# Sixteen-head attention of a four-stage transformer kernel: three bfloat16 parts of keys and queries become two float32r parts, on half of the array's rows each

## What was changed

Keys and queries are written as two float32r parts: ScalarE copies the product to float32r (high), VectorE subtracts it from the product (low). A head's stack has three products (high·high, low·high, high·low), 48 rows, and two rows for the maximum, 50 in all. Even heads stand on rows 0 to 49, odd heads on rows 64 to 113. The maximum job reads the same stacks, their first 48 rows; `kh` and `qh` are gone. Score products read 50 rows where they read 99. A maximum job's last piece has 66 columns where it had 65. The parts in DRAM are 4 bytes wide, two of them; `xn` and `xnT` have one buffer.

```diff
@@ project @@
-        parts = {"k": st.sb("kp", [P, PB, 3, KC, KEYS], BF16), "q": st.sb("qp", [P, PB, 3, KC, S], BF16)}
+        parts = {"k": st.sb("kp", [P, PB, 2, KC, KEYS], F32R), "q": st.sb("qp", [P, PB, 2, KC, S], F32R)}
...
-                    def subtract1(c):
-                        what, m, a, n = chunks[c]
-                        dve.wait_ge(first, b * NCH + c + 1)
-                        nc.vector.tensor_tensor(rest[:, (NCH * s + c) % RING, 0:n], ps_c[:, (NCH * s + c) % RING, 0:n],
-                                                out_of(what, s, 0, m, a, n), ALU.subtract).then_inc(left, 1)
-
-                    def subtract2(c):
+                    def low_part(c):
                         what, m, a, n = chunks[c]
-                        dve.wait_ge(second, b * NCH + c + 1)
-                        nc.vector.tensor_tensor(out_of(what, s, 2, m, a, n), rest[:, (NCH * s + c) % RING, 0:n],
-                                                out_of(what, s, 1, m, a, n), ALU.subtract).then_inc(third, 1)
+                        dve.wait_ge(high, b * NCH + c + 1)
+                        nc.vector.tensor_tensor(out_of(what, s, 1, m, a, n), ps_c[:, (NCH * s + c) % RING, 0:n],
+                                                out_of(what, s, 0, m, a, n), ALU.subtract).then_inc(low, 1)
@@ attend_heads @@
-Q_PART = [0, 1, 0, 1, 2, 0]
-K_PART = [0, 0, 1, 1, 0, 2]
+Q_PART = [0, 1, 0]
+K_PART = [0, 0, 1]
 TERMS = DH * len(Q_PART)
-STACK = TERMS + 3
-MAX_PARTS = 4
-MAX_ROWS = DH * MAX_PARTS
+STACK = TERMS + 2
+HALF = P // 2
...
-    REST = KEYS % MSPAN
+    REST = KEYS % MSPAN + KEYS % 2
...
-        ks, qs = st.sb("ks", [STACK, SLOTS, HG, KEYS], BF16), st.sb("qs", [STACK, SLOTS, HG, S], BF16)
-        kh, qh = st.sb("kh", [P, SLOTS, HG // 2, KEYS], BF16), st.sb("qh", [P, SLOTS, HG // 2, S], BF16)
+        ks, qs = st.sb("ks", [P, SLOTS, HG // 2, KEYS], F32R), st.sb("qs", [P, SLOTS, HG // 2, S], F32R)
...
                     for q, to, w in [(x, x * REST, REST) for x in range(QT)] if q is None else [(q, 0, MSPAN)]:
-                        nc.tensor.matmul(ps_m[:, n % MBANKS, 0, to:to + w], qs[0:MAX_ROWS, g, 2 * p, q * P:q * P + P],
-                                         ks[0:MAX_ROWS, g, 2 * p, a:a + w], start=True, stop=True)
-                        ins = nc.tensor.matmul(ps_m[:, n % MBANKS, 1, to:to + w],
-                                               qh[MAX_ROWS:2 * MAX_ROWS, g, p, q * P:q * P + P],
-                                               kh[MAX_ROWS:2 * MAX_ROWS, g, p, a:a + w], start=True, stop=True)
+                        for h in range(2):
+                            rows = slice(h * HALF, h * HALF + TERMS)
+                            ins = nc.tensor.matmul(ps_m[:, n % MBANKS, h, to:to + w], qs[rows, g, p, q * P:q * P + P],
+                                                   ks[rows, g, p, a:a + w], start=True, stop=True)
...
-                    nc.tensor.matmul(ps_s[0:r, score_slot(u, n), :], ks[:, g, j, kt * P:kt * P + r], qs[:, g, j, :],
+                    rows = slice(j % 2 * HALF, j % 2 * HALF + STACK)
+                    nc.tensor.matmul(ps_s[0:r, score_slot(u, n), :], ks[rows, g, j // 2, kt * P:kt * P + r], qs[rows, g, j // 2, :],
                                      start=True, stop=True).then_inc(s_mm, 1)
```

More of the change, by code:

```diff
@@ L14 @@
 F32 = mybir.dt.float32
+F32R = mybir.dt.float32r
 BF16 = mybir.dt.bfloat16
@@ L126, in project @@
         turned, xnT_ready = sem("pj_turned"), sem("pj_xnT")
-        mm, first, left, second, third = (sem(f"pj_{n}") for n in ("mm", "part1", "rest", "part2", "part3"))
+        mm, high, low = (sem(f"pj_{n}") for n in ("mm", "high", "low"))
         v_mm, v_out, stored = sem("pj_v_mm"), sem("pj_v_out"), [sem("pj_stored0"), sem("pj_stored1")]
         v_clear = sem("pj_v_clear")
-        NSTORE = 3 + 3 + 1
+        NSTORE = 2 + 2 + 1
         def out_of(parts_of, s, part, m, a, n):
@@ L163, in parts_out @@
                     def parts_out(n):
-                        for part in range(3):
+                        for part in range(2):
                             sp.dma_start(t[n + "_dram"][b, part].rearrange("(m p) n -> p m n", p=P),
-                                         parts[n][:, s, part, :, :]).then_inc(stored[s], 16)
-                    sp.wait_ge(third, b * NCH + NKC)
+                                         parts[n][:, s, part, :, :].bitcast(F32)).then_inc(stored[s], 16)
+                    sp.wait_ge(low, RING + b * NCH + NKC)
                     parts_out("k")
@@ L176, in step @@
                         sp.dma_start(ctx[:, s, :, :], t["ctxT_in"][b + PB]).then_inc(ctx_in[s], 16)
-                    sp.wait_ge(third, (b + 1) * NCH)
+                    sp.wait_ge(low, RING + (b + 1) * NCH)
                     parts_out("q")
@@ L205, in step @@
                             pe.wait_ge(ctx_in[s], i * 16 + 16)
-                        pe.wait_ge(left, b * NCH + c + 1)
+                        pe.wait_ge(low, b * NCH + c + 1)
                         for k in range(KC):
@@ L231, in step @@
                     for c, (what, m, a, n) in list(enumerate(chunks))[NKC:]:
[L232 removed]
+                        pe.wait_ge(low, b * NCH + c + 1)
                         for k in range(KC):
                             ins = nc.tensor.matmul(ps_c[:, (NCH * s + c) % RING, 0:n], w["wq"][:, k, m * P:m * P + P],
[L235 removed]
+                                                   xnT[:, k, :], start=k == 0, stop=k == KC - 1)
                         ins.then_inc(mm, 1)
@@ L254, in step, with high_part @@
                 def step(b, i, s, ahead):
-                    def part1(c):
+                    def high_part(c):
                         what, m, a, n = chunks[c]
@@ L258, in part1 @@
                         nc.scalar.activation(out_of(what, s, 0, m, a, n), ps_c[:, (NCH * s + c) % RING, 0:n],
-                                             ACT.Copy).then_inc(first, 1)
-                    def part2(c):
-                        what, m, a, n = chunks[c]
-                        act.wait_ge(left, b * NCH + c + 1 + RING)
-                        nc.scalar.activation(out_of(what, s, 1, m, a, n), rest[:, (NCH * s + c) % RING, 0:n],
-                                             ACT.Copy).then_inc(second, 1)
+                                             ACT.Copy).then_inc(high, 1)
                     act.wait_ge(stored[s], i * 16 * NSTORE + 1)
                     for c in range(NKC):
[L270 to L273, removed]
+                        high_part(c)
                     for kt in range(KT):
@@ L294, in _, with norms @@
                 nc.vector.memset(v[:, :, :, KT - 1, :], 0.0).then_inc(v_clear, 1)
-                dve.sem_inc(left, RING)
+                dve.sem_inc(low, RING)
                 dve.sem_inc(xnT_ready, 1)
                 dve.wait_ge(x_first, 16)
-                def norms(b, s):
-                    norm_tiles(nc, dve, Own(dve, own, b, 3), lambda q: t["x_tile"](b * QT + q), lambda q: xn[:, s, q, :],
+                def norms(b):
+                    norm_tiles(nc, dve, Own(dve, own, b, 3), lambda q: t["x_tile"](b * QT + q), lambda q: xn[:, q, :],
@@ L316, in step @@
                     for c in range(NKC):
[L317 to L320, removed]
+                        low_part(c)
                     dve.wait_ge(turned, b + 1)
-                    nc.vector.tensor_copy(xnT[:, s, :, :], ps_t[:, :, :]).then_inc(xnT_ready, 1)
+                    nc.vector.tensor_copy(xnT[:, :, :], ps_t[:, :, :]).then_inc(xnT_ready, 1)
                     if ahead:
@@ L324, in step @@
                         dve.wait_ge(x_rest, 16)
-                        norms(b + 1, 1 - s)
+                        norms(b + 1)
                     for c in range(NKC, NCH):
[L327 to L332, removed]
+                        low_part(c)
+                norms(0)
                 steps(dve, step)
-Q_PART = [0, 1, 0, 1, 2, 0]
-K_PART = [0, 0, 1, 1, 0, 2]
+Q_PART = [0, 1, 0]
@@ L355, in attend_heads @@
     MSPAN = 512
-    NFULL, REST = KEYS // MSPAN, KEYS % MSPAN
+    NFULL = KEYS // MSPAN
+    REST = KEYS % MSPAN + KEYS % 2
     NM = NFULL + 1
@@ L361, in attend_heads @@
     UNITS = B * G
-    NLOAD = 2 * len(Q_PART) + 2 * MAX_PARTS
+    NLOAD = 2 * 2 * len(Q_PART)
     INVERT_IN, INVERT_AT = 3, (14, 16, 18)
@@ L370, in attend_heads @@
     TURN_BEHIND = TURN_AT * HG
+    MROWS = HG // 2 * QT
+    MIN = 16 * 4
     def jobs_at(kt):
@@ L391, in attend_heads @@
         full = {n: st.sb(n + "f", [P, KC, D]) for n in "qkv"}
-        pmax, nmax = st.sb("pmax", [P, HG, QT, NM]), st.sb("nmax", [P, HG * QT])
-        mfull, mrest, mpart = st.sb("mfull", [HG * QT, P]), st.sb("mrest", [HG * QT, P]), st.sb("mpart", [HG * QT, 3, P], BF16)
+        pmax, nmax = st.sb("pmax", [P, 2, HG // 2, QT, NM]), st.sb("nmax", [P, HG * QT])
+        mfull, mpart = st.sb("mfull", [HG * QT, P]), st.sb("mpart", [HG * QT, 2, P], F32R)
```

(64 more changed lines are left out.)

11 lines of the change are left out of this document (4 added, 7 removed).

## The computation

```python
x = x + tanh(g_xattn[0]) * L0_xattn(ctx_1024, ctx_1024, layernorm(x), Wv, Wk, Wq, Wo, bo)   # the change is here
x = x + tanh(g_ffn[0]) * L0_ffn(layernorm(x), ...)      # 4 experts, top 1
x = x + tanh(g_xattn[1]) * L1_xattn(layernorm(x), ...)  # one head of 256
x = x + tanh(g_ffn[1]) * L1_ffn(x, ...)                 # memory of 4096 keys

def L0_xattn(values, keys, query, Wv, Wk, Wq, Wo, bo):  # x (8, 512, 256), ctx (8, 1601, 256)
    v, k, q = (values @ Wv.T), (keys @ Wk.T), (query @ Wq.T)      # 16 heads of 16
    energy = einsum('nqhd,nkhd->nhqk', q, k)
    attn = softmax(energy / sqrt(256), axis=3)
    return einsum('nhql,nlhd->nqhd', attn, v).reshape(N, -1, 256) @ Wo.T + bo
```

## The kernel as it stood

| | |
|---|---|
| time, median of 3 runs | 3437.7 us (3435.01 to 3442.34) |
| span of the profiled execution | 3438.2 us |
| busy over the span | TensorE 3287.8 us (96%), VectorE 2488.4 (72%), ScalarE 1598.3 (46%), GpSimd 461.0 (13%) |
| costliest lines of the first attention | L725 VectorE, maxima, 944.6 us; L662 ScalarE, exponentials, 895.2 us; L577 TensorE, scores, 513.8 us; L585 TensorE, values, 445.5 us; L551 and L553 TensorE, maximum products, 272.2 and 272.5 us |
| DMA | 257.27 MB, mean 75 GB/s |

### One profiled run, no edit

One profiled execution on the slowest core, in us unless ns is written; L12 is line 12 of the kernel. 1 busy time (PEld: TensorE's weight loads), 2 busy tenths in 40 slices (PEclk: granted clock), 3 DMA queues, 4 the chain that ended last, 5 costly groups with the idle time before them and its releaser, 6 DMA issues. The chain is left out here.

```text
span 3438.2 us, 61170 instructions
## 1 busy us (share of the span) xinstructions
PE 3287.8 (96%) x21500; PEld 1950.4 (57%) x21500; DVE 2488.4 (72%) x5515; ACT 1598.3 (46%) x2880; POOL 461.0 (13%) x538
## 2 busy tenths in 40 slices
PE   9988999999999999769979999969999999999999
PEld 5652222222222222458854444548898898888988
DVE  5556989898989888340026565478888888888885
ACT  5534888888888888412214344322222222222221
POOL 0022111111111101030015242200000000000000
PEclk9986999999999999879989999979999999999999
DMA  7686667576666661232112221130000000000000
GB/s 279 243 242 87 103 98 108 96 108 99 103 102 102 94 81 30 74 139 94 37 59 68 78 82 63 44 131 12 13 10 11 13 11 13 10 11 13 11 13 7
DMA packets 148301, 257.27 MB, mean 75 GB/s; under 512 B 23848, under 2 KB 99472, under 8 KB 147536
## 3 DMA queue, kind: packets, MB, share of 16 engines
q1 hardware_dynamic: 132752, 218.29, 30.0%
q0 software_dynamic: 10288, 31.21, 2.7%
q10 hardware_dynamic: 5008, 5.00, 0.5%
HBM read 170.38 MB, written 83.64 MB: 74 GB/s over the span
## 5 line engine op out<-in xcount | busy, mean ns | idle before, releaser
L725 DVE TENSOR_REDUCE at_pmax<-at_psm 128x2 f32<-128x1024 f32 (+1 forms) x832 | 944.6, 1178 | 135.5 <-PE at_psm L553 130.7
L662 ACT ACTIVATE ring<-at_pss 128x512 f32<-128x512 f32 (+1 forms) x1664 | 895.2, 595 | 207.7 <-PE at_pss L577 204.4
L577 PE MATMUL at_pss<-at_qs,at_ks 99*128 99x512 bf16 (+1 forms) x1664 | 513.8, 388 | 18.4 <-issue 11.2
L1892 PE MATMUL mt_psd<-mt_xl,mt_key_in 128*128 128x128 f32 x4096 | 491.5, 279 | 4.6 <-DMA mt_key_out<-m_out 4.6
L1892 PEld LDWEIGHTS mt_psd<-mt_xl,mt_key_in 128*128 128x128 f32 x4096 | 470.0, 193 | 6.0 <-DMA mt_key_out<-m_out 4.7
L1918 PE MATMUL mt_psu<-mt_key_out,mt_g 128*128 128x256 f32 x2048 | 447.4, 379 | 1.3 <-DVE mt_g L2130 1.3
L585 PE MATMUL at_pso<-ring,at_vw 128*32 128x512 f32 (+1 forms) x3328 | 445.5, 607 | 0.0
L1918 PEld LDWEIGHTS mt_psu<-mt_key_out,mt_g 128*128 128x128 f32 x2048 | 386.7, 190 | 52.6 <-DVE mt_g L2130 1.4
L577 PEld LDWEIGHTS at_pss<-at_qs,at_ks 99*128 99x128 bf16 (+1 forms) x1664 | 116.4, 98 | 495.8 <-ACT ring L662 429.2
L1980 ACT ACTIVATE mt_g<-mt_psd 128x512 f32<-128x512 f32 x256 | 152.8, 597 | 354.0 <-PE mt_psd L1892 353.6
L551 PE MATMUL at_psm<-at_ks,at_qs 64*128 64x512 bf16 (+1 forms) x1024 | 272.2, 344 | 11.3 <-DVE at_pmax L725 10.0
(11 more groups left out here) (240 smaller groups left out, 4204.2 us busy)
## 6 DMA issues: line engine op xcount, KB each, us to landing
at_ks<-k_dram SPq DMA_DIRECT2D x192, 200.1 KB, 6.7
k_dram<-pj_kp SPq DMA_DIRECT2D x24, 800.5 KB, 5.4
xs_dram<-at_qf POOLq DMA_DIRECT2D x68, 256.0 KB, 3.2
v_dram<-pj_v SPq DMA_DIRECT2D x8, 1664.0 KB, 6.6
at_vd<-v_dram SPq DMA_DIRECT2D x32, 416.0 KB, 10.5
wide_ctxT<-ctxT SPq DMA_DIRECT2D x8, 1601.0 KB, 7.0
at_kh<-k_dram SPq DMA_DIRECT2D x124, 100.1 KB, 5.6
at_qs<-q_dram SPq DMA_DIRECT2D x192, 64.0 KB, 6.8
```

The lines of the kernel that those rows point to most:

```text
L577: nc.tensor.matmul(ps_s[0:r, score_slot(u, n), :], ks[:, g, j, kt * P:kt * P + r], qs[:, g, j, :], start=True, stop=True).then_inc(s_mm, 1)
L662: nc.scalar.activation(pr[0:r, (NST * g + n) % PRING, :], ps_s[0:r, score_slot(u, n), :], ACT.Exp, scale=SCALE).then_inc(expd, 1)
L725: nc.vector.tensor_reduce(heads, found, AX.X, ALU.max).then_inc(m_red, 1)
L1892: ins = nc.tensor.matmul(ps_d[:, j % 2, y * P:y * P + P], key_in[:, k, j * YB + y, :], xl[:, s, k, :], start=k == 0, stop=k == KC - 1)
```

## A guess before measuring

VectorE was to take over from TensorE as the first attention's limit: 32.8 us per unit, 2.0 less, over about 30 units 60 us, so 3437.7 - 60 = 3378 us; 3335 to 3435 in 8 of 10 cases.

## Measured

The edit cost 0.78% of the run time.

The changed kernel takes 3464.9 us, median of 4 runs (3459.96 to 3470.18), against 3438.8 us for the kernel before (4 runs). The ratio is 1.0078, 95% interval 1.0064 to 1.0092: slower by 0.8%, where 1.7% faster was forecast. The profiled execution has a span of 3468.5 us, 30.3 us more than the one of before.

The account below looks back on a forecast made before the run.

Parts of the forecast that it names:

- TensorE set the pace of the first attention before: First attention: TensorE busy 447 of 450 us, VectorE 401, ScalarE 369; a unit takes 34.8 us, thirteen steps of 2.62.
- neighbouring heads' scores would pair in the two halves of the array: First attention: scores in different row halves run side by side, so 1.08 us of scores per step becomes about 0.55.
- the wait beside VectorE: First attention: 1.8 us per unit allowed over VectorE's 31.0 for TensorE's waits on score banks and maximum buffers, giving 32.8.
- if a float32r product streams its columns as fast as a bfloat16 one: First attention: condition on the paired scores taking about 0.55 us per step in place of 1.08.
- The way to the other side: First attention: half-rate float32r or exposed weight loads add 0.54 us in 416 steps, about 225 us, hence 3660; slower 0.13.
- projection and the rest would give nothing: Projection: TensorE is the limit, removed copies and subtractions stand beside it, wider stores and fewer steps about cancel; nothing given.

## Looking back

### Why the prediction was wrong

The forecast was 3378 us, 60 us less than before; measured were 3464.9 us, 26 us more. The 87 us between them are about 62 us of longer units (30 units of 34.86 us at full clock, forecast 32.8) and about 25 us in which TensorE's granted clock was lower.

**That TensorE set the pace of the first attention before** was right: it was busy 447 of 450 us, and a unit of 34.8 us was thirteen steps of 2.62 us of its products (34.1 us) and some longer steps.

**That neighbouring heads' scores would pair in the two halves of the array** was half right. The first and second score pair (two in 0.34 us where two took 0.54). With pairing alone undone a unit took 35.88 us instead of 34.86, so it is worth 1.0 us per unit. With float32r the third and fourth do not pair in the steps read: the fourth waits until the first exponential frees one of three score banks, and its weights are loaded only then. The scores of a step were forecast at about 0.55 us in place of 1.08; they took 0.34 and 0.80, 1.14 us with that wait.

**The step that failed is the wait beside VectorE**: TensorE was to need 2.1 us per step, and 1.8 us per unit above VectorE's 31.0 were to cover its waits for three score banks and two maximum buffers. In float32r the unit at full clock took 34.86 us, 3.9 above VectorE's 30.9. The sum also stood under a condition, "if a float32r product streams its columns as fast as a bfloat16 one". In a row of pairs that held: the four maximum products of a step took 0.53 us in float32r and 0.54 in bfloat16 before. What the sum left out is that a float32r product takes longer to its result and its weights longer to load, where other work waits for them.

With bfloat16 parts in the same layout a unit took 33.15 us, 2.25 above VectorE's 30.9 (forecast 32.8), and TensorE waited for VectorE's buffers 51.6 of 800 us, so there the overlap was nearly as forecast. That this kernel's 3382.5 us is close to the forecast is in part luck: the 30 units gave 48 us (forecast 60), and 13 us came from ahead of them, where nothing was forecast. The 82 us between it and the float32r kernel are these 13 us and two costs of the type:

1. *A longer loop.* A float32r score takes 474 ns from start to end and its weight load 186 ns; in bfloat16, with the same rows and columns, 385 and 94. The Trainium skill, page "TensorE: Matmul & The Clock Gate", section "Weight-path perf modes — Fast Weight Load (FWL) and DoubleRow", says that the fast weight load is on for 128 weights of a type other than FP32 and measures it at about twice the speed. The ratio of 186 to 94 ns in the traces is of that size, but no run here shows that the fast weight load is its cause. These lengths stand in a loop: first score, its exponential, the bank for the fourth score, the fourth score, the values. In the last unit, which has no maximum products, the float32r step at full clock was 2.66 us, as long as with them, and in bfloat16 2.45 us; the first score's later result made 0.11 us of the difference and the fourth score's own length 0.10 us. The kernel before, too, had a step of 2.45 us in its last unit: the loop was there, 0.17 us under TensorE's 2.62. So pairing took work off TensorE, and the loop through ScalarE, at 2.67 us, took back all of the gain.
2. *A lower granted clock.* This is **the main cause of the 26 us by which the kernel became slower**. In the profiled execution the last of the 32 units took 47.7 us at a mean granted clock of 0.57, where it took 31.2 us at 1.00, which is 16.5 of the 30.3 us between the two executions; about another 10 us are units in the middle in which the clock fell for a while. The longer loop has about 3 us in the middle and about 1.8 us of the last unit (33.0 us at full clock), together under 5. With the score products padded by zeros from 50 to 64 rows, pairing and type kept, the clock stayed at 1.00 in the last unit, which took 33.0 us, and the kernel took 3445.5 us, 19 of the 26 us back.

**The clock was no term of the prediction at all**, though the profile of the kernel before showed 1.00 and the change took half of the rows out of the scores. That is the second step that failed, and it decided the sign.

**The way to the other side** that the prediction named, float32r at half the rate and 3660 us, did not come. Float32r is slower when a product stands alone or comes first, not in a row of pairs.

**That projection and the rest would give nothing** was right for the change as made: up to the end of the first unit 336.4 us against 336.7, and behind the attention 2024.1 against 2024.4.

Two things stay open: why type and rows together move the clock; and which of the two, the loop or VectorE, would limit float32r if the scores had a fourth bank.

### What to carry to other kernels

Before a bottleneck's work is shortened, look for the loop behind it: here three score banks and one exponential closed a loop of nearly the same length (2.45 us behind a step of 2.62), and it was two terms of 0.1 us from deciding. A unit that lacks some of the bottleneck's work, as the last one here, shows such a loop bare. When a type is changed, treat its weight load and its time to the first result as terms of their own, and try the layout once in the old type. When fewer rows of the array are used, read the granted clock unit by unit; if it falls, rows of zeros may be the cheapest remedy.

### What the runs showed of the hardware that was not expected

The granted clock (of its two levels, 1.2 and 2.4 GHz, 1.00 is the higher one throughout and 0.5 the lower) depended on the type and the rows together. The last unit, which has only scores, exponentials and values, one profiled execution each:

| scores | rows | paired | granted clock | time of the unit |
|---|---|---|---|---|
| bfloat16 | 99 | no | 1.00 | 31.20 us |
| bfloat16 | 50 | no | 1.00 | 31.13 us |
| bfloat16 | 50 | yes | 1.00 | 30.66 us |
| float32r | 50 | yes | 0.57 | 47.70 us |
| float32r | 50 | yes, values and maximum jobs exchanged | 0.50 | 52.20 us |
| float32r | 50 | no | 0.78 | 39.42 us |
| float32r | 64 | yes | 1.00 | 32.99 us |
| float32r | 128 | no | 1.00 | 33.19 us |

TensorE's busy share does not explain it. The first row is the changed kernel just before its clock fell at 1403 us, the second the padded kernel's whole last unit, in which it did not fall (engine columns: TensorE, its weight loads, VectorE, ScalarE, GpSimd; then granted clock, DMA share, GB/s):

```profile
1389.00:1402.00 13.00, 10.35 (x62) 2.81 (x59) 1.68 (x3) 10.79 (x21) 1.27 (x1) 1.00 0.07 16
...
1387.74:1420.73 32.99, 26.61 (x152) 7.74 (x150) 1.68 (x3) 25.36 (x50) 1.27 (x1) 1.00 0.02 5
```

That is 80% busy where the clock then fell and 81% where it stayed; in the paired bfloat16 kernel it stayed at 24.04 of 30.66 us, 78%. Once the clock is low, a step takes 4.1 us, and in the changed kernel it stays low to the end of the unit. Why type and rows have this effect is not explained by these runs.

A product on one half of the rows can start ahead of a product that precedes it in the program and stands on the other half: with 50-row bfloat16 scores in the kernel before, the upper maximum product started 0.01 us after the first score and 0.22 us before the second, which precedes it in the program. With this one edit a unit took 0.83 us less and the kernel 20 us less, without any pairing being written; that the overlap is what gave it was not tested alone.
